# Attention scores in four row tiles of 32 partitions, two heads to a unit over two PSUM banks

## What was changed

The rows of a head get a tile of 32 partitions of their own (24 rows of the head, in P2 a 25th for the maximum), four heads one above the other in one tensor of q and one of k, without zero columns. A unit is now two heads and one 128-token tile of queries (P1) or of keys (P2): two matmuls of 24 or 25 rows, each in its row tile and into its own bank, over all the keys or queries that the causal mask leaves, 128 to 512 columns. The mask is written first, by two matmuls of 128 columns per P1 unit. There are eight units per group and pass, three slots of two banks, one maximum per P1 unit over 2 x 128 to 2 x 512 elements that goes straight to its place, and one exponential per P2 unit. Four sets of q and k tensors replace two, each loaded by two transfers; the maximum row of a group takes four transfers in place of one. The lags between the passes, the times of some side steps and the presetting of constants are moved with it.

```diff
@@ -45,12 +45,9 @@
-Q_UNITS = [(t, k) for t in range(TB) for k in range(t + 1)]
-K_UNITS = [(k, t) for k in range(TB) for t in range(k, TB)]
-UN = len(K_UNITS)
-K_LAST = [K_UNITS.index((k, TB - 1)) for k in range(TB)]
-K_DIAG = [K_UNITS.index((k, k)) for k in range(TB)]
-QR, MAX_ROW = 4 * 3 * DH, 96
+UN = 2 * TB
+HR = 32
+QR, MAX_ROW = 3 * DH, 3 * DH
...
-        qrow = [sb(f"qrow{i}", [P, S], F32R) for i in range(2)]
-        krow = [sb(f"krow{i}", [P, S], F32R) for i in range(2)]
+        qrow, krow = ([arena_r[:, 2 * S * i + o:2 * S * i + o + S] for i in range(4)] for o in (0, S))
-        kz, qz = ([arena_r[:, o + 2048 * i:o + 2048 * i + 2048].rearrange("p (h s) -> p h s", h=4) for i in range(2)]
-                  for o in (0, 4096))
-        tile_max = [sb(f"tile_max{i}", [P, TB, TB, 4]) for i in range(2)]
...
-        SL = [ps[:, i, :] for i in range(6)]
+        SL = [ps[:, 2 * i:2 * i + 2, :] for i in range(3)]
-        qk_rows = [[nc.dram_tensor(f"{n}_rows{b}", (NH * 3 * DH, S), F32, kind="Internal").ap() for n in "qk"]
-                   for b in range(B)]
+        qk_rows = [nc.dram_tensor(f"qk_rows{b}", (2, NH, HR, S), F32, kind="Internal").ap() for b in range(B)]
...
-        P_LAG, V_LAG = 17, 20
+        P_LAG, V_LAG = UN + 6, UN + 9
...
-                                              ("Q", UN * HG, -26, B), ("K", UN * HG, -25, B), ("V", UN * HG, -22, B),
-                                              ("M", UN, UN + 2, NG), ("OT", UN, V_LAG + 12, NG),
-                                              ("FT", UN * HG, V_LAG + 45, B), ("PO", UN * HG, V_LAG + 48, B)):
+                                              ("Q", UN * HG, -26, B), ("K", UN * HG, -25, B), ("V", UN * HG, -12, B),
+                                              ("M", UN, UN + 2, NG), ("OT", UN, V_LAG + UN + 2, NG),
+                                              ("FT", UN * HG, V_LAG + UN * HG + 5, B),
+                                              ("PO", UN * HG, V_LAG + UN * HG + 8, B)):
...
-                    if i >= V_LAG and n in K_LAST:
-                        plan_pe.append(("PV", 0, TB * g + K_LAST.index(n)))
+                    if i >= V_LAG and n % 2:
+                        plan_pe.append(("PV", 0, TB * g + n // 2))
...
-                    rows = qk_rows[b][n].rearrange("(h c d) s -> h c d s", c=3, d=DH)
                     for c in range(3):
                         src = qk_lo[n] if c == 1 + n else qk_hi[n]
-                        sp.dma_start(rows[:, c, :, :], src[:, :].bitcast(F32)).then_inc(qk_out, 16)
-
-            def heads_in(dst, src, landed):
-                for h in range(4):
-                    r = slice(24 * h, 24 * h + 24)
-                    sp.dma_start(dst[r, h, :].bitcast(F32), src[r, :]).then_inc(landed, 16)
-
-            def group_rows(g, n):
-                return qk_rows[g // HG][n][QR * (g % HG):QR * (g % HG) + QR, :]
-
-            def first_scores_in(g):
+                        sp.dma_start(qk_rows[b][n, :, DH * c:DH * c + DH, :], src[:, :].bitcast(F32)).then_inc(qk_out, 16)
+
+            def group_in(g):
                 if g % HG == 0:
                     sp.wait_ge(qk_out, 96 * (g // HG + 1))
-                if g >= 2:
-                    sp.wait_ge(p1_done, UN * (g - 1))
-                sp.dma_start(qrow[g % 2][0:QR, :].bitcast(F32), group_rows(g, 0)).then_inc(p1_in[g % 2], 16)
-                heads_in(kz[g % 2], group_rows(g, 1), p1_in[g % 2])
-
-            def second_scores_in(g):
-                if g >= 2:
-                    sp.wait_ge(p2_done, UN * (g - 1))
-                sp.dma_start(krow[g % 2][0:QR, :].bitcast(F32), group_rows(g, 1)).then_inc(p2_in[g % 2], 16)
-                heads_in(qz[g % 2], group_rows(g, 0), p2_in[g % 2])
+                if g >= 4:
+                    sp.wait_ge(p2_done, UN * (g - 3))
+                for n, rows in enumerate((qrow, krow)):
+                    heads = qk_rows[g // HG][n, 4 * (g % HG):4 * (g % HG) + 4, :, :].rearrange("h r s -> (h r) s")
+                    sp.dma_start(rows[g % 4].bitcast(F32), heads).then_inc(qk_in[g % 4], 16)

             def max_in(g):
                 sp.wait_ge(misc_free, at["M", ST_AT, g] + 1)
-                row = qz[g % 2][MAX_ROW:MAX_ROW + 1, :, :].rearrange("p h (t q) -> p (h t) q", q=P)
-                sp.dma_start(row.bitcast(F32), mrow[g % 2][0:4 * TB, :].bitcast(F32)).then_inc(mx_in[g % 2], 16)
-
+                for h in range(4):
+                    sp.dma_start(qrow[g % 4][HR * h + MAX_ROW:HR * h + MAX_ROW + 1, :].rearrange("p (t q) -> p t q", q=P).bitcast(F32),
+                                 mrow[g % 2][TB * h:TB * h + TB, :].bitcast(F32)).then_inc(mx_in[g % 2], 16)
+
+            sp.wait_ge(ones_set, 1)
+            for b in range(B):
+                sp.dma_start(qk_rows[b].rearrange("n h r s -> (n h) r s")[:, QR:HR, :],
+                             pt_b[0:2 * NH, 0:S].unsqueeze(1).broadcast_to([2 * NH, HR - QR, S])).then_inc(ones_out, 16)
             rows_out(0)
-            sp.wait_ge(krow_zero, 2)
-            first_scores_in(0)
-            second_scores_in(0)
+            sp.wait_ge(ones_out, 16 * B)
+            group_in(0)
+            group_in(1)
             for g in range(NG):
-                if g + 1 < NG:
-                    first_scores_in(g + 1)
                 if g >= 1:
                     max_in(g - 1)
-                    second_scores_in(g)
                 if g % HG == 1 and g // HG + 1 < B:
                     rows_out(g // HG + 1)
+                if g + 2 < NG:
+                    group_in(g + 2)
             max_in(NG - 1)
             sp.wait_ge(pv_done, TB * NG)
             sp.dma_start(stage, w1).then_inc(in_w1, 16)
...
                     besides(key, i)
                     if key in ("f0", "f1") and i < NF:
                         weigh(int(key[1]), i)
+                    if key == "f0" and i in (12, 14, 16, 18):
+                        c = arena_f[:, 4096 + 1024 * (i // 2 - 6):4096 + 1024 * (i // 2 - 5)]
+                        pool.memset(c, 0.0).then_inc(pool_own, 1)
+                    if key == "f0" and i == 20:
+                        pool.wait_ge(pool_own, 6)
+                        for n in range(2):
+                            pool.memset(va[n][:, :, :, DH], 1.0).then_inc(presets, 1)
...
-                    pool.memset(arena_r[:, :].bitcast(F32), 0.0).then_inc(presets, 1)
-                    pool.memset(arena_f[:, 4096:8192], 0.0).then_inc(pool_own, 1)
+                    pool.memset(pt_b[:, 0:S], 1.0).then_inc(ones_set, 1)
                     for i in range(2):
                         pool.memset(mpad[i][:, :], 0.0).then_inc(presets, 1)
-                        pool.memset(tile_max[i][:, :, :, :], -BIG).then_inc(presets, 1)
-                        pool.memset(qrow[i][:, :].bitcast(F32), 0.0).then_inc(presets, 1)
-                        pool.memset(krow[i][:, :].bitcast(F32), 0.0).then_inc(krow_zero, 1)
-                    pool.wait_ge(pool_own, 3)
-                    for i in range(2):
-                        pool.memset(va[i][:, :, :, DH], 1.0).then_inc(presets, 1)
                     pool.memset(onesb[:, :], 1.0).then_inc(presets, 1)
...
             def exp_unit(j):
                 g, n = divmod(j, UN)
-                k, t = K_UNITS[n]
-                src = SL[slots.index(("P2", j)) % 6].rearrange("p (h q) -> p h q", h=4)
+                k, p = divmod(n, 2)
                 sc.wait_ge(p2_done, j + 1)
-                if g and n in K_DIAG:
+                if g and p == 0:
                     sc.wait_ge(pv_done, TB * (g - 1) + k + 1)
-                sc.activation(pt[k][:, :, P * (t - k):P * (t - k) + P], src, ACT.Exp,
+                if g == 0 and k == 2:
+                    sc.wait_ge(ones_out, 16 * B)
+                sc.activation(pt[k][:, 2 * p:2 * p + 2, :], SL[slots.index(("P2", j)) % 3][:, :, 0:S - P * k], ACT.Exp,
                               scale=DH ** -0.5).then_inc(exp_done, 1)
...
             def max_unit(i):
                 g, n = divmod(i, UN)
-                t, k = Q_UNITS[n]
-                src = SL[slots.index(("P1", i)) % 6].rearrange("p (h k) -> p h k", h=4)
+                t, p = divmod(n, 2)
                 v.wait_ge(p1_done, i + 1)
-                v.tensor_reduce(tile_max[g % 2][:, t, k, :], src, X, ALU.max).then_inc(max_done, 1)
-                if n == UN - 1:
-                    v.wait_ge(max_done, i + 1)
-                    if g >= 2:
-                        v.wait_ge(misc, at["M", ST_AT, g - 2] + 1)
-                    v.tensor_reduce(mpad[g % 2][:, 0:4 * TB].rearrange("p (h t) -> p h t", h=4),
-                                    tile_max[g % 2][:, :, :, :].rearrange("p t k h -> p h t k"), X, ALU.max,
-                                    negate=True).then_inc(mx_done, 1)
+                if i == 0:
+                    v.wait_ge(presets, PRESETS)
+                if g >= 2 and n == 0:
+                    v.wait_ge(misc, at["M", ST_AT, g - 2] + 1)
```

(72 more changed lines are left out.)

## What the kernel has to compute

```python
h, (b, s, _) = 16, in_features.shape
q, k, v = (_proj_heads(in_features, w, h) for w in (q_w, k_w, v_w))   # b, h, s, 8
mask = jnp.triu(jnp.full((s, s), -1e8), k=1)[None, None]
scores = jnp.einsum('bhqd,bhkd->bhqk', q, k) / sqrt(8) + mask
attn = jax.nn.softmax(scores, axis=-1)
out = jnp.einsum('bhqk,bhkd->bhqd', attn, v)
out = out.transpose(0, 2, 1, 3).reshape(b, s, -1)
return jnp.einsum('bsv,mv->bsm', out, o_w)
```

## Where the time went without the edit

| what | value |
|---|---|
| median of 3 runs | 671.86 us (671.75 to 673.15) |
| profiled execution, its own time | 673.04 us |
| its span | 671.2 us |
| mean granted TensorE clock | 0.882 of full speed |
| PE busy | 503.6 us (75%) |
| DVE busy | 425.5 us (63%) |
| ACT busy | 286.6 us (43%) |
| POOL busy | 232.4 us (35%) |
| first and last P1 matmul start | 147.1 us, 341.6 us |
| last PV matmul starts | 356.6 us |
| P1, P2 matmuls | 160 each, mean 462 and 465 ns |
| DVE maxima, ACT exponentials | 160 each, mean 685 ns and about 600 ns |

### One profiled run, no edit

The page is one execution under the profiler, slowest core; times in us unless marked ns, Lnnn a source line. Parts: engine busy times, 40 slices in busy tenths (PEclk is TensorE's granted clock), DMA queues, the critical chain, the costliest instruction groups (busy, mean ns, idle before and its releaser), DMA issues. The chain is left out here.

```text
span 671.2 us, 9321 instructions
## 1 busy us (share of the span) xinstructions
PE 503.6 (75%) x3104; PEld 378.7 (56%) x3104; DVE 425.5 (63%) x1255; ACT 286.6 (43%) x504; POOL 232.4 (35%) x241
## 2 busy tenths in 40 slices
PE   0579998986997997899998996969934935245393
PEld 0468887763544544544545885857824933144393
DVE  6767857337775775777734785884544736586381
ACT  2344554431663654465576454643511305510130
POOL 7134444230231121212223443535531452227245
PEclk9979999987998997999999998998965976655597
DMA  7500000413321421522106000000012030011200
GB/s 246 153 1 0 2 1 1 132 33 95 119 93 49 144 72 29 161 71 63 60 26 251 0 17 2 28 5 24 10 33 77 26 95 4 16 47 46 75 25 30
DMA packets 32879, 39.63 MB, mean 59 GB/s; under 512 B 4706, under 2 KB 21632, under 8 KB 32576
## 3 DMA queue, kind: packets, MB, share of 16 engines
q1 hardware_dynamic: 30784, 35.21, 17.1%
q0 software_dynamic: 2048, 3.83, 1.7%
HBM read 24.52 MB, written 14.81 MB: 59 GB/s over the span
## 5 line engine op out<-in xcount | busy, mean ns | idle before, releaser
L471 POOL TENSOR_TENSOR act<-act,xf 128x512 f32<-128x512 f32 x64 | 84.7, 1323 | 132.7 <-ACT xf L578 109.4
L841 DVE TENSOR_REDUCE tile_max<-ps 128x4 f32<-128x512 f32 x160 | 104.5, 685 | 35.3 <-PE ps L1214 17.6
L828 DVE TENSOR_TENSOR act<-sil,ps 128x512 f32<-128x512 f32 x72 | 49.2, 684 | 68.3 <-ACT sil L571 68.1
L1171 PEld LDWEIGHTS ps<-wds,act 128*128 128x128 f32 x576 | 77.2, 195 | 9.0 <-POOL act L471 2.8
L587 ACT ACTIVATE arena_f<-ps 128x512 f32<-128x512 f32 x112 | 62.4, 599 | 40.8 <-PE ps L1227 40.5
L1171 PE MATMUL ps<-wds,act 128*128 128x128 f32 x576 | 77.7, 278 | 2.4 <-POOL act L471 2.4
L1227 PE MATMUL ps<-arena_r,krow 128*128 128x512 f32 x160 | 73.0, 465 | 0.2
L1211 PE MATMUL ps<-arena_r,qrow 128*128 128x512 f32 x160 | 71.6, 462 | 1.2 <-DVE xs L833 1.1
L1110 PE MATMUL ps<-cst,xn 128*128 128x128 f32 x96 | 19.5, 339 | 69.8 <-DVE xn L740 67.3
L571 ACT ACTIVATE sil<-ps 128x512 f32<-128x512 f32 x72 | 43.1, 598 | 52.8 <-PE ps L1094 52.7
L1092 PE MATMUL ps<-xh,wuh 128*128 128x512 f32 x144 | 59.6, 414 | 0.0
(11 more groups left out here) (195 smaller groups left out, 1109.7 us busy)
## 6 DMA issues: line engine op xcount, KB each, us to landing
arena_f<-in_w SPq DMA_DIRECT2D x2, 2048.0 KB, 10.4
qrow<-q_rows SPq DMA_DIRECT2D x16, 192.0 KB
arena_r<-k_rows SPq DMA_DIRECT2D x64, 48.0 KB
krow<-k_rows SPq DMA_DIRECT2D x16, 192.0 KB
arena_r<-q_rows SPq DMA_DIRECT2D x64, 48.0 KB
disp<-empty SPq DMA_DIRECT2D x2, 1056.0 KB, 7.8
xd<-disp SPq DMA_DIRECT2D x16, 132.0 KB, 2.4
q_rows<-q_hi SPq DMA_DIRECT2D x8, 256.0 KB, 3.0
```

The source lines that it names most:

```text
L471: pool.tensor_tensor(act[:, n % 3, :], act[:, n % 3, :], cbs[m % 2], ALU.mult).then_inc(cw_done, 1)
L828: v.tensor_tensor(act[:, n % 3, :], sil[:, n % 2, :], GU[n % 2][:, 1, :], ALU.mult).then_inc(mul_done, 1)
L841: v.tensor_reduce(tile_max[g % 2][:, t, k, :], src, X, ALU.max).then_inc(max_done, 1)
L1171: ins = pe.matmul(YF[b % 2][:, P * j:P * j + P], act[:, n % 3, P * j:P * j + P], wds[:, (k - 1) % NK, :], start=(k == 0 and j == 0), stop= ...
```

## Timing with the edit

The kernel now needs 12.7% more time.

The changed kernel takes 759.12 us (median of 4 runs, 750.78 to 761.8) against 672.0 us before (4 runs): a ratio of 1.127, with a 95% interval of 1.118 to 1.136. It is slower by 87 us. Its profiled execution took 757.52 us, with a span of 755.8 us.

The account below looks back on a forecast made before the run. TensorE was taken to set the attention's pace: 5.7 us a group becomes 4.2, less 0.3 for tighter slots, leaving 1.2 us times 16 groups, 19 us saved. Forecast 653 us, range 630 to 685.

Parts of the forecast that it names:

- The score matmuls overlap and halve their passes: Attention scores on TensorE: two row tiles run side by side, halving a group's columns from 2 x 5,120 to 2 x 2,560.
- The strongest way to the slower side that was forecast: Attention scores: row tiles don't overlap, 6.6 us a group plus 0.5 for tighter slots, 694 us; chance of slower 0.22.
- That is 4.2 us in place of 5.7 us: TensorE time for a group's scores and masks: about 2.4 us of scores plus 1.8 us of masks, against 5.7 before.
- the forecast was 19 us: Whole attention: 1.2 us saved in each of 16 groups, 19 us in all.
- Three slots with larger units leave less slack: Score slots in the attention: a maximum of 1,024 elements delays the next matmul needing its banks; 0.3 us a group lost.
- VectorE's share: Maxima in the attention: eight instructions for ten and no last reduction, 0.3 to 0.6 us less in a group.
- The forecast's 0.22 us for two masks: First-pass masks on TensorE: 128 columns at about 0.11 us each at most, 1.8 us for a group's sixteen.
- One pass: A unit's pair of score matmuls: overlapping row tiles cost one pass over at most 512 columns, priced at 0.24 us.

## Afterwards

### Why the prediction was wrong

The main cause of the 87 us is TensorE's clock. With the scores in row tiles the engine was granted 1.2 GHz, the lower of its two levels, from 140 us on for nearly the whole attention; the granted clock between 200 and 340 us fell from 0.96 to 0.51 of 2.4 GHz. The kernel before fell to the lower level at its first scores too, 0.57 from 147 to 151 us, but was back at 1.00 from 151 us; with row tiles the clock did not come back. The attention grew from 209.5 to 306.7 us. With each score matmul contracting all 128 rows instead, and every other instruction of the change kept, the clock was 1.00, the attention took 208.7 us and the kernel 661.45 us. With the row tiles kept and two full-array matmuls added to each first-pass unit, the clock was 1.00 as well and the kernel took 721.57 us instead of 759.12, in spite of the added work (median of six runs; two took 774 us). The same number of passes added in row tiles left the clock at 0.50, and the kernel took 831 to 853 us.

Point by point:

- **The score matmuls overlap and halve their passes: right.** A pair of 512 columns was over in 0.56 us at 1.2 GHz, where two passes one after the other would take 0.86. The strongest way to the slower side that was forecast, tiles that don't overlap, is not what happened. The Trainium skill, "TensorEngine Tiling (Array Packing)", section "Key Properties", says that different tiles can work in parallel and that a change of tiling mode drains the engine; both agree with the traces here (the pair's 0.56 us; and at full clock 0.21 us from mask to score with row tiles, against 0.09 us where the scores use the whole array).
- **"That is 4.2 us in place of 5.7 us" for the scores and masks of a group (four heads of one batch row): the step that failed.** It priced every pass at 0.24 us for 512 columns, a row of the kernel before at full clock, and so took for granted that the new matmuls would be granted the same clock. At 1.2 GHz the price of a pass is 0.43 us, and the clock applies to the product with the values (PV), the transposes and the projections of the attention too, which the change does not touch: PV's eight matmuls of 512 columns went from 1.06 to 1.94 us. The clock was not among the risks named, although the kernel before showed stretches below full clock.
- **How much the row tiles would be worth at full clock.** With two full-array matmuls added to each of 128 units, the attention took 263.7 us at a clock near 1.00. Taking off the 0.58 us that they hold the engine in each unit, 74 us, leaves 190 us. But part of that seems to be a change of the array's shape that the masks behind them would bear otherwise: two more of them, which bring no such change, add only 0.45 us to a unit (1.03 us for four), and taking off 128 x 0.45 = 58 us leaves 206 us. So the estimate for row tiles at full clock is 190 to 206 us against 209.5 before, 4 to 20 us less, and waits that the added work covered would come on top; the forecast was 19 us. The clock then costs 101 to 117 us. No run had the changed kernel at full clock without added work, so this split is an estimate.
- **"Three slots with larger units leave less slack", 0.3 us a group: real, and larger at full clock.** With 128 rows in each score matmul, TensorE waited 9.4 us in all for maxima to free a slot, 0.6 us a group, against 0.2 us in all before the change; the attention did not grow by it (208.7 us against 209.5), with other waits shorter and the mean clock over it at 0.99 instead of 0.94. In the changed kernel itself, at half clock, these waits came to 2.6 us and decided nothing.
- **VectorE's share: right.** A maximum of 1,024 elements took 1.23 us, against 1.2 by the forecast's estimate, and the maxima took 0.5 us a group less (128 x 0.825 us, against 160 x 0.685 and 16 x 0.268 for the last reductions, over 16 groups), where 0.3 to 0.6 was forecast. It is not in the forecast's sum, since TensorE sets the pace.
- **The changes of shape were not priced.** Leaving the masks out, with their two changes of shape in each of 128 units, took 46.4 us off the attention, and the clock stayed at 0.53. By the 0.09 us that the two masks of a unit take at full clock without a change, and twice that at half clock, about 23 of the 46.4 us are the masks' own and the rest goes with the changes of shape (an estimate). The forecast's 0.22 us for two masks came close by luck: at full clock it was 0.21 us, more than half of it the change to row tiles. "One pass" for a pair of 512 columns, 0.24 us, was too little even at full clock, where it took 0.33 us. The changes of shape are a second cost, not the main one.
- **The start of the kernel was missed.** The prediction looked at the attention alone. The change also drops or moves the presetting of large zero areas, and everything ahead of the attention ran 11.7 us earlier, because four VectorE instructions beside those memsets went from 13.65 to 1.54 us. That gain is in the measured time: +97.2 - 11.7 and -0.9 behind the attention give the 84.6 us between the two spans. That the memsets are the reason is read from the two traces; no run put them back alone.

What in the row tiles keeps the clock down, how few rows they use or that they are tiles, was not separated.

### What to carry to other kernels

Work counted in column passes is priced at a clock, and the clock depended here on what the passes were: after putting small contractions into row tiles, look at the granted clock of the stretch before anything else, since a busy row of nines says nothing about it. A stage that halves the passes of some of its matmuls and then runs at half the clock has gained nothing on these, and loses on all others. Every change between row tiles and the whole array wants a price of its own in the sum. Large one-off memsets on GpSimd belong where no VectorE work is on the critical path.

### What the runs showed of the hardware that was not expected

Row-tile matmuls of 24 and 25 rows left the clock at 0.50 with TensorE busy for 140.00 of 140 us. The Trainium skill, "TensorE: Matmul & The Clock Gate", Part 1, says that a gate sets the clock from how busy the engine has been recently. If that is taken as the busy time of the profile, this case does not agree (140.00 of 140 us, and 0.50). By these runs row tiles do not hold the clock up, while matmuls over the full array between them did in the profiled run (1.00).

Two GpSimd memsets of 6.92 and 3.50 us and the short ones behind them held up VectorE's normalisation of four tiles for 13.65 us instead of 1.54. The Trainium skill, "SBUF — State Buffer", section "Who interferes with whom", describes an exclusive lock on a port pair that VectorE's faster modes and GpSimd share; the trace agrees in that the first of the four VectorE instructions, begun at 7.07 us, took 13.08 us and so ended right behind the last memset, at 20.06 us. It waited out the whole row of memsets, which follow one another without a gap; which mode VectorE was in the trace does not show.
